# Routing intermediates moved to PSUM, and the first chunk of a fused modulation and MoE kernel reordered

**Profile.** One profiled execution on the slowest core, in us unless ns is written; L12 is line 12 of the kernel. 1 busy time (PEld: TensorE's weight loads), 2 busy tenths in 40 slices (PEclk: granted clock), 3 DMA queues, 4 the chain that ended last, 5 costly groups with the idle time before them and its releaser, 6 DMA issues.

```text
span 360.7 us, 4657 instructions
## 1 busy us (share of the span) xinstructions
PE 349.3 (97%) x1600; PEld 277.6 (77%) x1600; DVE 218.7 (61%) x408; ACT 164.2 (46%) x280; POOL 144.9 (40%) x108
## 2 busy tenths in 40 slices
PE   7889799999999999999999999999999999999996
PEld 6667577878887888878888788887888788888884
DVE  4899597759455692566735685545936559234223
ACT  5753565355371454524552454614546154525331
POOL 1574464124632245314551245413454135523551
PEclk9999999999999999999999999999999999999999
DMA  7700701700431005310331104310041101411001
GB/s 259 313 0 3 288 5 60 291 2 1 176 118 58 0 16 162 116 58 0 100 123 77 52 0 155 137 58 0 2 174 58 58 0 40 151 44 61 0 0 59
DMA packets 9597, 29.55 MB, mean 82 GB/s; under 512 B 1392, under 2 KB 2288, under 8 KB 9584
## 3 DMA queue, kind: packets, MB, share of 16 engines
q1 hardware_dynamic: 9008, 28.97, 21.8%
q10 hardware_dynamic: 576, 0.43, 0.4%
HBM read 25.07 MB, written 4.33 MB: 81 GB/s over the span
## 4 chain that ended last, share of the span: by engine, by line
PE 85%; DVE 9%; DMA 3%; issue 1%; ACT 1%; SPq 0%; DVEq 0%; ACTq 0%
PE first_ps L247 15%; PE first_ps L252 15%; PE first_ps L248 15%; PE out_ps L252 11%; PE out_ps L248 11%; PE out_ps L247 11%; DVE hid L655 2%; PE x_ps L247 2%; PE x_ps L248 2%; PE x_ps L252 2%; DMA comb_b<-comb_rows 1%; PE x_ps L296 1%; DMA w_sb<-in_w_dram 1%; DVE above L602 1%; DVE comb_s L628 1%
## 5 line engine op out<-in xcount | busy, mean ns | idle before, releaser
L770 POOL TENSOR_TENSOR hid_lo<-hid,hid_hi 128x512 fp32r<-128x512 f32 x95 | 129.3, 1364 | 198.1 <-ACT hid_hi L469 198.1
L247 PE MATMUL first_ps<-x_hi,w_hi 128*128 128x512 f32 x256 | 101.9, 398 | 3.3 <-DVE nonlin L643 2.2
L248 PE MATMUL first_ps<-x_hi,w_lo 128*128 128x512 f32 x256 | 100.7, 393 | 0.0
L252 PE MATMUL first_ps<-x_lo,w_hi 128*128 128x512 f32 x256 | 98.3, 394 | 0.5 <-DVE x_lo L573 0.5
L655 DVE TENSOR_TENSOR hid<-nonlin,comb_b 128x512 f32<-128x512 f32 x64 | 49.6, 785 | 73.0 <-ACT nonlin L461 58.9
L461 ACT ACTIVATE nonlin<-first_ps 128x512 f32<-128x512 f32 x64 | 38.2, 599 | 86.2 <-PE first_ps L252 86.1
L252 PE MATMUL out_ps<-hid_lo,w_hi 128*128 128x512 f32 x192 | 76.4, 398 | 0.6 <-POOL hid_lo L770 0.6
L247 PE MATMUL out_ps<-hid_hi,w_hi 128*128 128x512 f32 x192 | 75.8, 395 | 1.2 <-ACT hid_hi L469 1.2
L248 PE MATMUL out_ps<-hid_hi,w_lo 128*128 128x512 f32 x192 | 76.0, 396 | 0.0
L469 ACT ACTIVATE hid_hi<-hid 128x512 fp32r<-128x512 f32 x96 | 60.0, 625 | 23.4 <-DVE hid L655 23.4
L247 PEld LDWEIGHTS first_ps<-x_hi,w_hi 128*128 128x128 f32 x256 | 48.1, 188 | 16.8 <-issue 3.7
(11 more groups left out here) (73 smaller groups left out, 239.4 us busy)
## 6 DMA issues: line engine op xcount, KB each, us to landing
comb_b<-comb_rows SPq DMA_DIRECT2D x32, 512.0 KB, 4.0
x_sb<-in_x_dram SPq DMA_DIRECT2D x7, 512.0 KB, 5.3
out_dram<-out_sb SPq DMA_DIRECT2D x7, 512.0 KB, 2.6
w_sb<-in_w_dram SPq DMA_DIRECT2D x6, 512.0 KB, 9.9
x_sb<-in_x_dram SPq DMA_DIRECT2D x2, 256.0 KB, 3.2
w_sb<-in_w_dram SPq DMA_DIRECT2D x2, 256.0 KB, 5.5
comb_rows<-combT SPq DMA_DIRECT2D x32, 4.0 KB
w_sb<-in_w_dram ACTq DMA_DIRECT2D x2, 128.0 KB, 4.3
```

What stands on the lines that cost most here:

```text
L247: nc.tensor.matmul(out_ap, hi_l, hi_r, start=start, stop=False)
L248: nc.tensor.matmul(out_ap, lo_l, hi_r, start=False, stop=False)
L252: return nc.tensor.matmul(out_ap, hi_l, lo_r, start=False, stop=stop)
L770: G.tensor_tensor(hid_lo[:, r, :], hid[:, r, :], f32(hid_hi[:, r, :]), ALU.subtract).then_inc(lo_done[r], 1)
```

**Timings so far.**

| quantity | value |
|---|---|
| profiled execution: its own time, its span | 362.47 us, 360.7 us |
| granted clock of TensorE, mean | 1.0 |
| busy: TensorE matmul, VectorE, ScalarE, GpSimd | 97%, 61%, 46%, 40% |
| large matmuls: spacing of starts in a full stretch | 0.23 us |
| TensorE busy from 70 to 345 us | 275.0 of 275 us |
| TensorE busy in 12 to 24, 24 to 36, 36 to 48 us | 11.91, 9.79, 9.76 of 12 us each |
| TensorE's wait for `x_lo` (VectorE), all | 0.5 us, once, at 58.9 us |
| first matmul of the modulated layer, and of the first layer | 6.21 us, 12.09 us |
| combine weights of chunk 0 complete (`comb_done`) | 32.7 us |
| end of the issue of unit 5's first layer | 31.4 us |
| `above` sum (L602) over the 8 chunks, mean | 0.685 us |

**Task.**

```python
def _L0_cond_ref(Efou, y, weight):
    ys = y * scale                                     # scale = 1/sqrt(256)
    d = jax.lax.rsqrt(jnp.einsum('bi,io->bo', ys * ys, weight * weight) + EPS)
    return jnp.einsum('bsi,io->bso', Efou * ys[:, None, :], weight) * d[:, None, :]

def _L1_cond_ref(x, t_emb, router_w, router_t_w, router_bias, sw1, sw3, sw2, rw1, rw2):
    x_flat = x.reshape(N, C)
    shared_out = jnp.einsum('nh,dh->nd', jax.nn.silu(x_flat @ sw1.T) * (x_flat @ sw3.T), sw2)
    t_bias_flat = ...                                  # t_emb @ router_t_w.T, for each token
    s = jax.nn.sigmoid((x_flat @ router_w.T + t_bias_flat).astype(jnp.float32))
    _, topk_idx = jax.lax.top_k(s + router_bias, TOP_K)    # 2 of 8
    s_sel = jnp.take_along_axis(s, topk_idx, axis=1)
    denom = jnp.sum(s_sel, axis=1, keepdims=True)
    gates = jnp.where(denom > EPS, s_sel / (denom + EPS), 1.0 / TOP_K)
    combine = jnp.sum(gates[:, :, None] * jax.nn.one_hot(topk_idx, N_EXPERTS), axis=1)
    H = jax.nn.gelu(jnp.einsum('nd,ehd->enh', x_flat, rw1), approximate=False)
    O = jnp.einsum('enh,edh->end', H, rw2)
    out = (shared_out + jnp.einsum('end,ne->nd', O, combine)) / (N_SHARED + TOP_K)

x = x + _L0_cond_ref(x, cond_1024, L0_cond_weight)
x = x + _L1_cond_ref(x, cond_1024, ...)
```

**Patch.** The intermediate values of routing that were in SBUF (`lgT`, `above`, the first `tie`, `rank`, `denom`, `gate_f`, `comb_s`) lie in the two `x2_ps` banks. `score` and `sel` are computed twice, into PSUM and into SBUF, so that an operation on two of them reads one from each. TensorE waits for `comb_done` before it writes the modulated layer into these banks. `w0` comes in one DMA instead of two; its squares are taken first on VectorE, the demodulation matmuls go ahead of the low products of block 0, and in block 1 each output half is finished before the other. `MOD_AT` is 5: chunk 1's modulated layer is behind unit 5; its router runs ahead of the second layer of the same place as before, unit 7, instead of behind it. The split of `w2` piece 1 and that of `w1` piece 3 change places.

```diff
-MOD_AT = 6
+MOD_AT = 5
...
-        lgT = sb("lgT", [P, TT, Q])
...
         lg_ps = x2_ps[0]
+        lgT_ps = x2_ps[1][:, 0:TT * Q].rearrange("p (b e) -> p b e", b=TT)
+        tie_ps, above_ps = (x2_ps[1][:, j * TT * E * E:(j + 1) * TT * E * E]
+                            .rearrange("p (b e f) -> p b e f", b=TT, e=E) for j in range(2))
+        score_ps, sel_ps, rank_ps, comb_s_ps = (x2_ps[0][:, j * TT * E:(j + 1) * TT * E]
+                                                .rearrange("p (b e) -> p b e", b=TT) for j in range(4))
+        denom_ps, gate_f_ps = (x2_ps[0][:, 4 * TT * E + j * TT:4 * TT * E + (j + 1) * TT] for j in range(2))
...
-        cond_in, small_in, w0_in = sem("cond_in"), sem("small_in"), sems("w0_in", KC)
+        cond_in, small_in, w0_in = sem("cond_in"), sem("small_in"), sem("w0_in")
...
             def modulated(k, first=False):
 
                 cols = [slice(o * P, (o + 1) * P) for o in range(KC)]
+                if not first:
+                    pe.wait_ge(comb_done, k)
                 for c in range(KC):
                     pe.wait_ge(xs_hi_done, KC * k + c + 1)
                     if first:
                         pe.wait_ge(w0_lo_done, c + 1)
-                    for o in range(KC):
-                        high(x2_ps[o][:], w0_hi[:, c, cols[o]], w0_lo[:, c, cols[o]], xs_hi[:, c, :], c == 0)
-                    pe.wait_ge(xs_lo_done, KC * k + c + 1)
-                    for o in range(KC):
-                        mm = low(x2_ps[o][:], w0_hi[:, c, cols[o]], xs_lo[:, c, :], c == KC - 1)
-                        if c == KC - 1:
-                            mm.then_inc(l0_done, 1)
-                    if first and c == 0:
-                        demodulation()
-                        time_bias()
+                    if c == 0:
+                        for o in range(KC):
+                            high(x2_ps[o][:], w0_hi[:, c, cols[o]], w0_lo[:, c, cols[o]], xs_hi[:, c, :], True)
+                        if first:
+                            demodulation()
+                            time_bias()
+                        pe.wait_ge(xs_lo_done, KC * k + c + 1)
+                        for o in range(KC):
+                            low(x2_ps[o][:], w0_hi[:, c, cols[o]], xs_lo[:, c, :], False)
+                    else:
+                        for o in range(KC):
+                            high(x2_ps[o][:], w0_hi[:, c, cols[o]], w0_lo[:, c, cols[o]], xs_hi[:, c, :], False)
+                            pe.wait_ge(xs_lo_done, KC * k + c + 1)
+                            low(x2_ps[o][:], w0_hi[:, c, cols[o]], xs_lo[:, c, :], True).then_inc(l0_done, 1)
 
             def router(k, par):
 
...
                 for u in range(1, U):
                     first_layer(u, 0, 0, True)
                     if u == MOD_AT:
-                        pe.wait_ge(lgT_done, 1)
                         modulated(1)
+                    if u == MOD_AT + 2:
+                        router(1, 1)
                     if u >= LAG:
                         second_layer(u - LAG, 0, True)
-                    if u == MOD_AT + 1:
-                        router(1, 1)
 
             def chunk(k, par, last=False):
                 for u in range(U):
...
             def router_score(k):
                 act.wait_ge(route[0], k + 1)
+                nc.scalar.activation(score_ps, lg[:], ACT.Sigmoid).then_inc(score_done, 1)
                 nc.scalar.activation(score[:], lg[:], ACT.Sigmoid).then_inc(score_done, 1)
 
             def w2_split(j):
...
                 nonlinear(1, 0)
                 hidden_hi(0, 0, True)
                 router_score(0)
-                w1_split(3)
+                w2_split(1)
                 hidden_hi(1, 0, True)
                 nonlinear(2, 0)
                 nonlinear(3, 0)
                 scaled_hi(1, 1)
                 hidden_hi(2, 0, True)
-                w2_split(1)
+                w1_split(3)
                 hidden_hi(3, 0, True)
                 nonlinear(SU, 0)
                 for u in range(SU + 1, U):
                     nonlinear(u, 0)
-                    if u == MOD_AT + 2:
+                    if u == MOD_AT + 3:
                         router_score(1)
                     hidden_hi(u - 1, 0, True)
-                    if u == MOD_AT + 1:
+                    if u == MOD_AT + 2:
                         w2_split(2)
                     if u == MOD_AT + 4:
...
-            for c in range(KC):
-                act.dma_start(w0_sb[:, c], w0[:, c]).then_inc(w0_in[c], 16)
+            act.dma_start(w0_sb[:], w0).then_inc(w0_in, 16)
...
+            act.wait_ge(w0_in, 16)
             for c in range(KC):
-                act.wait_ge(w0_in[c], 16)
                 nc.scalar.activation(w0_hi[:, c], w0_sb[:, c], ACT.Copy).then_inc(w0_hi_done, 1)
                 if c == 0:
                     act.wait_ge(ys_done, 1)
                 act.wait_ge(x_first[c], 16)
                 scaled_hi_of(c, 0, 0)
-            for c in range(KC):
-                act.wait_ge(w1_first[c], 16)
-                nc.scalar.activation(w1_hi[:, 0, c], w1_sb[:, 0, c], ACT.Copy).then_inc(w1_hi_done[0], 1)
+            act.wait_ge(w1_first[0], 16)
+            nc.scalar.activation(w1_hi[:, 0, 0], w1_sb[:, 0, 0], ACT.Copy).then_inc(w1_hi_done[0], 1)
             act.wait_ge(demod_in, 1)
             nc.scalar.activation(demod_tmp[:], var_ps, ACT.Sqrt).then_inc(demod_root, 1)
+            act.wait_ge(w1_first[1], 16)
+            nc.scalar.activation(w1_hi[:, 0, 1], w1_sb[:, 0, 1], ACT.Copy).then_inc(w1_hi_done[0], 1)
 
             nc.scalar.activation(score[:, 0, 0:1], comb_pad[:, 0, 0:1], ACT.Sigmoid)
...
                 dve.wait_ge(lg_mm, k + 1)
                 for q in range(P // Q):
                     rows = slice(q * Q, (q + 1) * Q)
-                    op = V.transpose(lgT[rows].rearrange("p b e -> p (b e)"), lg_ps[rows, q * P:(q + 1) * P])
+                    op = V.transpose(lgT_ps[rows].rearrange("p b e -> p (b e)"), lg_ps[rows, q * P:(q + 1) * P])
                 op.then_inc(lgT_done, 1)
                 dve.wait_ge(lgT_done, k + 1)
                 tb = tb_all[:, bass.ds(k, 1), :].broadcast_to([P, TT, E])
-                V.tensor_tensor(lg[:], lgT[:, :, 0:E], tb, ALU.add).then_inc(route[0], 1)
+                V.tensor_tensor(lg[:], lgT_ps[:, :, 0:E], tb, ALU.add).then_inc(route[0], 1)
             def ranks(k):
                 full = [P, TT, E, E]
-                dve.wait_ge(score_done, k + 1)
-                V.tensor_tensor(sel[:], score[:], bias_sb.unsqueeze(1).broadcast_to([P, TT, E]),
-                                ALU.add).then_inc(route[1], 1)
-                dve.wait_ge(route[1], k + 1)
-                other, own = sel[:].unsqueeze(2).broadcast_to(full), sel[:].unsqueeze(3).broadcast_to(full)
-                V.tensor_tensor(tie[:], other, own, ALU.is_equal).then_inc(route[2], 1)
-                V.tensor_tensor(above[:], other, own, ALU.is_gt).then_inc(route[3], 1)
+                dve.wait_ge(score_done, 2 * k + 2)
+                bias = bias_sb.unsqueeze(1).broadcast_to([P, TT, E])
+                V.tensor_tensor(sel[:], score_ps, bias, ALU.add).then_inc(route[1], 1)
+                V.tensor_tensor(sel_ps, score_ps, bias, ALU.add).then_inc(route[1], 1)
+                dve.wait_ge(route[1], 2 * k + 2)
+                other, own = sel_ps.unsqueeze(2).broadcast_to(full), sel[:].unsqueeze(3).broadcast_to(full)
+                V.tensor_tensor(tie_ps, other, own, ALU.is_equal).then_inc(route[2], 1)
+                V.tensor_tensor(above_ps, other, own, ALU.is_gt).then_inc(route[3], 1)
                 dve.wait_ge(route[2], k + 1)
-                V.tensor_tensor(tie[:], tie[:], earlier_sb.unsqueeze(1).broadcast_to(full),
+                V.tensor_tensor(tie[:], tie_ps, earlier_sb.unsqueeze(1).broadcast_to(full),
                                 ALU.mult).then_inc(route[4], 1)
                 dve.wait_ge(route[4], k + 1)
                 dve.wait_ge(route[3], k + 1)
-                V.tensor_tensor(above[:], above[:], tie[:], ALU.add).then_inc(route[5], 1)
+                V.tensor_tensor(above_ps, above_ps, tie[:], ALU.add).then_inc(route[5], 1)
                 dve.wait_ge(route[5], k + 1)
-                V.tensor_reduce(rank[:], above[:], AX.X, ALU.add).then_inc(route[6], 1)
+                V.tensor_reduce(rank_ps, above_ps, AX.X, ALU.add).then_inc(route[6], 1)
             def gates(k, first):
                 full = [P, TT, E]
                 chosen = TOP_K - 0.5
                 dve.wait_ge(route[6], k + 1)
-                V.scalar_tensor_tensor(out=s_sel[:], in0=rank[:], scalar=chosen, in1=score[:],
+                V.scalar_tensor_tensor(out=s_sel[:], in0=rank_ps, scalar=chosen, in1=score[:],
                                        op0=ALU.is_lt, op1=ALU.mult).then_inc(route[7], 1)
                 dve.wait_ge(route[7], k + 1)
-                V.tensor_reduce(denom[:], s_sel[:], AX.X, ALU.add).then_inc(route[8], 1)
```

(30 more changed lines are left out.)

**Predicted.** TensorE was taken to set the time, busy without a gap from 70 us on, so only the first 60 us could give anything: 362.5 - 4.3 (waits) + 0.2 (prologue) = 358.4 us, range 357.0 to 360.6.

**After the run.** New time over old: 0.9837, so faster.

The changed kernel takes 357.84 us (median of 6 runs, 356.94 to 359.91), against 363.24 us before (6 runs, 361.95 to 365.19): ratio 0.9837, 95% interval 0.9804 to 0.987.

A forecast was written before the change was run, and what follows sets the result against it.

The forecast's parts named there:

- Two slow operations, 4.2 us: First chunk's routing on VectorE: sum into above 2.51 to about 0.4 us, comb_s 2.35 to about 0.2 us.
- the 4.0 us that the combine weights must gain: First chunk: TensorE's waits for SiLU product, hid_hi and hid_lo, 2.2 + 1.2 + 0.6 us; combine weights must come that much sooner.
- TensorE's waits in the opening chunk and at its border, 4.8 us, of which 4.3 are kept: First 60 us: SiLU product 2.2, hid_hi 1.2, hid_lo 0.6, x_lo 0.5, router 0.3 us go; 4.3 us counted as gain.
- The modulated layer one unit sooner gives back 0.5 us at the border of chunk 1: Chunk 1's modulated layer and router move one unit forward, so TensorE's 0.5 us wait for x_lo should go.
- The prologue costs 0.2 us net: Kernel start: w0 in one piece starts TensorE 0.8 us later; earlier demodulation and block 0's early finish recover most.
- The way to the other side, TensorE held at comb_done, 364.5 us: PSUM operands do not free VectorE, TensorE waits for comb_done before chunk 1's modulated layer, late w0 adds 0.8 us: about 364.5 us.

The follow-up runs named there:

- the kernel whose prologue zeroes weights: Kernel before, routing in SBUF, five low weight halves zeroed in the prologue and GpSimd's subtractions for them cut to 8 columns: 357.82 us against 364.19 us, ratio 0.984.

**Why the prediction was right, and where it missed.**

**The main cause.** The kernel became faster because VectorE's routing no longer stands behind GpSimd. The change moved the operands of routing from SBUF to PSUM; in the first chunk the sum of 256 elements per partition fell from 2.51 to 0.43 us, the product of 32 from 2.35 to 0.20 us, and the combine weights were complete at 26.3 instead of 32.7 us. With this move alone the kernel took 359.49 us against 364.19 us, 0.9861 of the time (0.9807 to 0.9916); with the rest of the change alone as far as it touches the first chunk's order, 1.0015. The whole change stands at 0.9837 (0.9804 to 0.987), so what the rest adds to the move is not clear of noise. And with everything left in SBUF but GpSimd's five long subtractions cut to 8 columns, the two operations took 0.43 and 0.19 us and the kernel 0.984 of the time before. Over the eight chunks the product of 32 took between 0.192 and 2.349 us with its operands in SBUF, and 0.195 or 0.196 us with one of them in PSUM. The Trainium skill, in "SBUF — State Buffer", section "Who interferes with whom", says that a VectorE instruction with two SBUF inputs contends with a GpSimd instruction that reads SBUF, and that one with at most one SBUF input, outside the 2-port modes, does not; its section "Summary: rules for kernel authors" says that the one that comes second waits until the other is done. The traces agree: 2.35 us for an operation of 0.19 us that began 0.09 us after a GpSimd instruction of 2.40 us; and with one input in PSUM the product for ties and the sum, both of 256 elements, took 0.41 and 0.43 us in the midst of GpSimd's subtractions.

**Two slow operations, 4.2 us, which cover the 4.0 us that the combine weights must gain.** Right, but little more than half of it: five operations of the first chunk's routing had been held up, and they gave back 7.7 us. The addition of the time bias fell from 1.48 to 0.19 us, the product for ties from 1.52 to 0.41 us, and the gate factor from 1.28 to 0.17 us. Counted from the first layer's start, the combine weights came 7.3 us sooner.

**TensorE's waits in the opening chunk and at its border, 4.8 us, of which 4.3 are kept.** Here the forecast was right in kind and slightly small in size. Between the first layer's start and the end the kernel needed 343.9 instead of 348.6 us, so 4.7 us went. The waits for the SiLU product, hid_hi, hid_lo and x_lo (4.5 us) all went. With the PSUM move alone it is 343.0 us, 5.6 us less. The 1.1 us beyond the four waits are the router's wait (0.4 us) and about 0.1 us that each of the six waits costs in addition: behind one, the second matmul starts 0.31 to 0.34 us after the first instead of 0.23 us.

**The modulated layer one unit sooner gives back 0.5 us at the border of chunk 1.** The 0.5 us went, but this step credits the wrong part. The new order alone does remove the wait for x_lo; the PSUM move alone, with the order of before, removes it too, so the order adds nothing to the move. The rows point to routing of chunk 1, whose gate factor took 1.29 us, not 0.16, beside a GpSimd subtraction of 1.30 us: with only GpSimd's long weight subtractions cut, that hold-up and the wait of 0.5 us both stayed. The router, for its part, did not move a unit forward; it now runs ahead of the second layer of the same unit, and its wait went with the PSUM move alone as well. The new order is a risk that the faster routing pays for. Alone it made TensorE wait 3.0 us for xs_lo and then run at a granted clock of 0.57 for 4 us, and in the changed kernel 0.3 us of that wait are left. With PSUM routing the medians do not tell the two orders apart: 357.35 us and 357.26 us, both with 24 warm-up matmuls. In their traces the new order needed 343.6 us from the first layer's start to the end, the old one 343.0 us, so it rather costs than gains.

**The prologue costs 0.2 us net: w0 in one piece lands near 5.8 us, TensorE starts 0.8 us later.** This step missed. w0 as a whole was there at 5.47, 5.16 and 6.05 us in three traces, about when its first half alone was there before (4.94 to 5.53 us), while the second half came at 6.53 to 7.36 us. TensorE began 0.5 us later, not 0.8. In the profiled execution the first layer was then 0.9 us late, not 0.2, and eight matmuls ran at half rate after the clock fell to 0.53; that term was not in the sum. With 24 instead of 18 warm-up matmuls, so that TensorE does not stand still for 1.4 us before w0 comes, the clock stayed at 1.00 and the first layer began at 11.87 us, sooner than the 12.09 us of before. What the new prologue is worth stays open. In traces without a stretch at half rate, leaving out the kernel whose prologue zeroes weights, the first layer began at 12.09, 12.54 and 12.66 us with the old one, and at 11.87 and 12.57 us with the new one. Put back to the old one (with PSUM routing and 24 warm-up matmuls) the kernel had a median of 359.89 us, against 357.26 us on the same chip for the new one with the old order of the first chunk; but the intervals of their ratios, 0.9813 to 0.9886 and 0.975 to 0.983, overlap, and their two profiled executions took 357.52 and 357.39 us.

**The total.** The forecast of 358.4 us lies 0.6 us above the measured 357.84 us, and the match is in part luck. In the profiled pair two errors of opposite sign nearly cancel: 4.7 us gained behind the first layer's start instead of 4.3, and 0.9 us lost ahead of it instead of 0.2, which makes 3.8 us where 4.1 had been forecast. The 5.4 us between the medians are more because the profiled executions lie 0.8 us to either side of them; these 1.6 us are spread that no trace explains.

**The way to the other side, TensorE held at comb_done, 364.5 us.** It did not come, because the PSUM operands did free VectorE: comb_done was there at 26.3 us, and TensorE reached the modulated layer at 30.85 us. That slow routing can hold up a modulated layer that comes sooner was sound, though: with routing left in SBUF and the new order, TensorE waited 3.0 us for xs_lo, behind routing on the same engine. That this kernel took 364.47 us, the very number of this step, is chance: it was 0.3 us above the 364.19 us of before in the same measurement, not 2.0.

**What to carry to other kernels.**

When a small VectorE operation shows several times its usual duration, look at what GpSimd runs in the same microseconds, and put one of the two inputs into an idle PSUM bank before reordering anything. Compare one kernel's rows of one operation with each other: 0.42 against 2.51 us for the same sum names the problem, while the mean over all chunks (0.69 us) hides it. A reordering that moves TensorE to a consumer sooner was worth nothing here while the producer was late: it took away short waits of 0.4 to 1.2 us and made one of 3.0 us.

**What the runs showed of the hardware.**

A wait can cost more than its length. In the kernel with the new order alone, TensorE stood 3.0 us and then ran eight matmuls some 0.43 us apart instead of 0.23, at a granted clock of 0.57. In the changed kernel the clock fell at 8.8 us, behind a pause of 1.4 us and a row of eight 16-column matmuls; behind pauses of 0.9 to 1.3 us with the same row, in five other traces, matmuls of this stretch stayed 0.23 us apart. What made it fall is not shown beyond that. The Trainium skill, in "TensorE: Matmul & The Clock Gate", section "Wait — 56ns, not 53.3ns?", gives 426.7 ns from start to start for 512 columns at the lower level; the traces agree with 0.43 us.

The granted clock that the profile prints does not always show it. In the kernel with the PSUM move alone it reads 1.00 from 6.7 to 8.8 us, in its stretch

```profile
6.70:8.80 2.10, 2.07 (x5) 1.68 (x6) 2.09 (x5) 1.97 (x5) 0.16 (x1) 1.00 1.04 394
```

while these matmuls of the same trace start 0.43 us apart:

```profile
7.32 0.63 PE L248 MATMUL x_ps<-xs_hi,w_lo 128*128 128x512 f32 x1
7.75 0.63 PE L247 MATMUL x_ps<-xs_hi,w_hi 128*128 128x512 f32 x1
8.18 0.63 PE L248 MATMUL x_ps<-xs_hi,w_lo 128*128 128x512 f32 x1
```

The distance between starts of equal matmuls is the surer reading.
